# One explicit instruction order per engine in the attention stage of a decoder block

### What is the reference?

```python
x = x + attn(layernorm(x))            # 16 heads of 32, softmax by blocks of 128 keys
x = x + xattn(layernorm(x), ctx)      # energies q k^T from ctx, softmax, applied to layernorm(x)
x = x + ffn(layernorm(x))             # 8 experts; the first two have low-rank additions to each matrix

# attn, over key blocks j
m_ij = max(s); p = exp(s - m_ij); l_ij = sum(p)
m_new = maximum(m, m_ij); alpha = exp(m - m_new); beta = exp(m_ij - m_new)
l_new = alpha * l + beta * l_ij
out = alpha * l / l_new * out + beta * l_ij / l_new * (p @ v)

# ffn
mid = silu(x @ Wg + lowrank) * (x @ Wu + lowrank)
y = sum_e weights[e] * (mid_e @ (Wd_e + lowrank))
```

### What does the change do?

`PLAN`, `BANK`, `BEFORE` and `UNIT_SPLIT` go; TensorE, VectorE, ScalarE and GpSimd each get a written sequence of their own. Maxima are issued by halves, exponentials and weighting by heads. The low-rank products take their bank pair as an argument: numbers 8 and 10 use banks 2 and 3, the others 6 and 7. The functions themselves compute what they did. In the feed-forward part only the waits of the first two steps for their banks change. The core of the diff:

```diff
-def fix(p):                       # TensorE: bank[6 + half]; VectorE: banks[:, 6:8, :]
+def fix(p, dst):                  # TensorE: bank[dst + half]; VectorE: banks[:, src:src + 2, :]

 # VectorE, start of the units
-            maxima(0)
-            block_sums(0, 0)
-            block_sums(0, 1)
-            coefficients(0)
-            for k in range(QB):
-                values_weight_low(k)
-            maxima(1)
-            dve.wait_ge(wr_hi_made, 1)
-            dve.tensor_tensor(wr_lo...)
-            fill("V0")
-            fill("V1")
+            values_weight_low(0)
+            values_weight_low(1)
+            maxima(0, 0)
+            maxima(0, 1)
+            differences(0)
+            values_out(0, 6)
+            block_sums(0, 0)
+            block_sums(0, 1)
+            coefficients(0)
+            values_out(1, 7)
+            maxima(1, 0)
+            maxima(1, 1)
...
 # VectorE, the last pieces
-            for name in ("M1", "F8", "N1", "F9", "F10", "O1", "F11", "P1", "U1"):
-                fill(name)
+            first_stats(1, 0)
+            fix(7, 6)
+            first_norm(1)
+            fix(8, 2)
+            fix(9, 6)
+            second_stats(1, 1)
+            second_norm(1)
+            fix(10, 2)
+            own_low(1, 5)
+            fix(11, 6)

 # TensorE, from the first projections on
-            fill("K0")
-            fill("C0")
-            scores(0)
-            fill("C1")
-            fill("K1")
-            fill("Q1")
-            fill("V0")
-            scores(1)
-            fill("V1")
-            for n in range(NUNIT): ...
+            context(0, 6)
+            keys(0, 4, first)
+            context(1, 7)
+            keys(0, 4, second)
+            queries(1, 7)
+            keys(1, 6, first)
+            keys(1, 6, second)
+            scores(0)
+            values(0, 6, first)
+            values(0, 6, second)
+            values(1, 7, first)
+            values(1, 7, second)
+            pe.wait_ge(v_made, 1)
+            keys(2, 6, first)
+            scores(1)
+            keys(2, 6, second)
+            queries(2, 7)
+            turn_weighed(0, 0)
+            turn_weighed(0, 1)
...
+            turn_weighed(2, 0)
+            turn_weighed(2, 1)
+            turn_att(2, 6)
+            turn_att(3, 7)
+            pe.wait_ge(aT_made, 4)
+            fix(0, 6)
...
 # TensorE, the last pieces
+            fix(7, 6)
+            fix(8, 2)
+            fix(9, 6)
+            turn_own1(1, 4)
+            second_residual(1, 1)
+            cross(1, 1, first)
+            cross(1, 1, second)
+            fix(10, 2)
+            fix(11, 6)
+            turn_own(1, 5)
```

More of the change, by code:

```diff
@@ L325, in unit_low @@
                     .then_inc(lo_made[m], 1)
+            queries_weight_low(1)
             keys_weight_low(1)
-            queries_weight_low(1)
-            for k in range(QB, KB):
-                values_weight_low(k)
[L331 to L334, removed]
+            values_weight_low(2)
+            values_weight_low(3)
             keys_weight_low(2)
             queries_weight_low(2)
[L337 to L344, removed]
+            weigh(0, 0)
+            add_bias(0)
+            weigh(0, 1)
+            keys_weight_low(3)
+            weigh(0, 2)
+            weigh(0, 3)
+            weigh(1, 0)
+            weigh(1, 1)
+            queries_weight_low(3)
+            weigh(1, 2)
+            weigh(1, 3)
+            weigh(2, 0)
+            weigh(2, 1)
+            weigh(2, 2)
+            weigh(2, 3)
+            weigh(3, 0)
+            weigh(3, 1)
+            weigh(3, 2)
+            weigh(3, 3)
+            weigh(4, 0)
+            weigh(4, 1)
+            weigh(4, 2)
+            weigh(4, 3)
+            unit_low(0, 1)
+            weigh(5, 0)
+            weigh(5, 1)
+            unit_low(0, 0)
+            weigh(5, 2)
+            weigh(5, 3)
+            weigh(6, 0)
+            add_bias(1)
+            weigh(6, 1)
+            weigh(6, 2)
+            weigh(6, 3)
+            weigh(7, 0)
+            weigh(7, 1)
+            weigh(7, 2)
+            weigh(7, 3)
+            unit_low(1, 1)
+            unit_low(0, 2)
+            unit_low(1, 0)
+            unit_low(1, 2)
             for u in range(2, NU):
@@ L386, in context_out, with exponentials @@
                 act.activation(cqk[:, i, :], bank[src], ACT.Identity, bias=c_bias[:, i:i + 1]).then_inc(cqk_made, 1)
[L388 to L391, removed]
+            def exponentials(n, i):
+                act.wait_ge(neg_max_made, 2 * n + i // 2 + 1)
+                act.activation(e_tiles[:, HG * (n % 2) + i, :], bank[i], ACT.Exp, bias=neg_max_s[:, n % 2, i:i + 1]).then_inc(exp_made, 1)
             def gains(n):
@@ L479, in _ @@
+            inverse_deviation(3, 3, (var_made, 4), rstd_made)
             xT_high(0)
[L480 removed]
             xT_high(1)
[L482 removed]
             xT_high(2)
[L484 removed]
             keys_weight_high(0)
             xT_high(3)
[L487 removed]
+            queries_out(0, 5)
+            queries_weight_high(1)
             keys_weight_high(1)
[L489 removed]
@@ L490, in _ @@
-            fill("K0")
-            fill("C0")
-            exponentials(0, range(HG))
-            gains(0)
-            fill("C1")
-            for k in range(KB):
-                values_weight_high(k)
-            fill("K1")
-            fill("Q1")
-            keys_weight_high(2)
+            context_out(0, 6)
+            context_out(1, 7)
+            values_weight_high(0)
+            values_weight_high(1)
+            queries_out(1, 7)
+            values_weight_high(2)
+            values_weight_high(3)
@@ L500, in _ @@
+            keys_out(0, 4)
+            keys_out(1, 6)
+            keys_weight_high(2)
+            keys_weight_high(3)
+            exponentials(0, 0)
+            exponentials(0, 1)
+            exponentials(0, 2)
+            exponentials(0, 3)
+            gains(0)
             queries_weight_high(2)
-            exponentials(1, range(HG))
+            keys_out(2, 6)
+            exponentials(1, 0)
+            exponentials(1, 1)
+            exponentials(1, 2)
             gains(1)
-            keys_weight_high(3)
+            keys_first(0, 0)
@@ L504, in _ @@
+            exponentials(1, 3)
+            queries_out(2, 7)
+            keys_first(0, 1)
             queries_weight_high(3)
[L505 to L510, removed]
-                        fill(name)
[L512 to L524, removed]
@@ L525, in _ @@
-            for name in ("M1", "N1", "T1", "O1", "P1", "U1"):
-                fill(name)
+            exponentials(2, 0)
+            keys_first(0, 2)
+            keys_first(0, 3)
+            att_exp(0, 6)
+            att_exp(1, 7)
+            heads_out(0)
+            router_weights_high()
+            exponentials(2, 1)
+            exponentials(2, 2)
+            exponentials(2, 3)
+            keys_first(1, 0)
+            keys_first(1, 1)
+            keys_out(3, 6)
+            queries_out(3, 7)
@@ new lines, in _ @@
+            keys_first(1, 2)
+            gains(2)
+            keys_first(1, 3)
+            att_out(0, 6)
+            att_out(1, 7)
+            exponentials(3, 0)
+            exponentials(3, 1)
+            att_exp(2, 6)
+            att_exp(3, 7)
+            heads_out(1)
+            exponentials(3, 2)
+            exponentials(3, 3)
+            att_out(2, 6)
+            att_out(3, 7)
+            gains(3)
+            keys_first(2, 0)
+            keys_first(2, 1)
+            keys_first(2, 2)
@@ new lines, in _ @@
+            keys_first(2, 3)
+            keys_first(3, 0)
+            heads_out(2)
+            exponentials(4, 0)
+            exponentials(4, 1)
+            exponentials(4, 2)
+            keys_first(3, 1)
+            exponentials(4, 3)
+            keys_first(3, 2)
+            keys_first(3, 3)
+            unit_high(0, 1)
+            gains(4)
+            unit_high(0, 2)
+            keys_first(4, 0)
+            exponentials(5, 0)
+            exponentials(5, 1)
+            heads_out(3)
@@ new lines, in _ @@
+            exponentials(5, 2)
+            exponentials(5, 3)
+            keys_first(4, 1)
+            unit_high(0, 0)
+            unit_high(1, 1)
+            gains(5)
+            keys_first(4, 2)
+            keys_first(4, 3)
+            exponentials(6, 0)
+            exponentials(6, 1)
+            exponentials(6, 2)
+            exponentials(6, 3)
+            heads_out(4)
+            first_sum_out(0, 6)
+            keys_first(5, 0)
+            keys_first(5, 1)
+            inverse_deviation(4, 0, (own_var_made, 1), own_rstd_made)
@@ new lines, in _ @@
+            keys_first(5, 2)
+            keys_first(5, 3)
+            gains(6)
+            unit_high(1, 0)
+            own1_out(0, 7)
+            heads_out(5)
+            exponentials(7, 0)
+            exponentials(7, 1)
+            exponentials(7, 2)
+            exponentials(7, 3)
+            gains(7)
```

(328 more changed lines are left out.)

138 lines of the change are left out of this document (35 added, 103 removed).

### What did one profiled run look like?

The page is one execution under the profiler, slowest core; times in us unless marked ns, Lnnn a source line. Parts: engine busy times, 40 slices in busy tenths (PEclk is TensorE's granted clock), DMA queues, the critical chain, the costliest instruction groups (busy, mean ns, idle before and its releaser), DMA issues.

```text
span 305.5 us, 4636 instructions; the slowest of 8 cores (302.2 to 305.5 us)
## 1 busy us (share of the span) xinstructions
PE 261.1 (85%) x1750; PEld 206.5 (68%) x1750; DVE 167.4 (55%) x281; ACT 142.8 (47%) x264; POOL 127.8 (42%) x89
## 2 busy tenths in 40 slices
PE   1699949997488858978869998699999999999995
PEld 1565638474354333553459997599999999999994
DVE  3628581667769646742432478855574443535352
ACT  2437343366634382861043852446554555455230
POOL 0030958050505547692004463347676555665100
PEclk9999989999979995999978999999999999999999
DMA  7789960000002216135002205296968666772001
GB/s 182 214 302 218 318 221 1 3 0 0 2 0 59 80 47 161 28 112 137 0 2 70 70 2 123 83 239 178 246 176 261 175 178 206 207 194 82 2 0 69
DMA packets 28326, 35.51 MB, mean 116 GB/s; under 512 B 2448, under 2 KB 19472, under 8 KB 28304
## 3 DMA queue, kind: packets, MB, share of 16 engines
q1 hardware_dynamic: 28304, 35.22, 41.8%
HBM read 34.69 MB, written 0.52 MB: 115 GB/s over the span
## 4 chain that ended last, share of the span: by engine, by line
PE 63%; DVE 21%; ACT 9%; issue 4%; DMA 1%; ACTq 0%; SPq 0%; DVEq 0%
PE banks L1110 8%; PE banks L1115 8%; PE banks L1111 8%; PE banks L84 5%; PE banks L85 5%; PE banks L86 5%; DVE row_max L608 3%; DVE raw L653 3%; PE banks L915 3%; DVE sums L620 2%; PE banks L965 2%; PE banks L983 2%; ACT e_tiles L391 2%; ACT whi L448 2%; PE banks L856 2%
## 5 line engine op out<-in xcount | busy, mean ns | idle before, releaser
L324 POOL TENSOR_TENSOR wlo<-raw,whi 128x1024 fp32r<-128x1024 f32 x34 | 81.4, 2399 | 86.7 <-ACT whi L448 86.6
L1110 PE MATMUL banks<-own_both,whi 128*128 128x256 f32 x256 | 65.8, 289 | 4.3 <-DVE mid L828 3.6
L1111 PE MATMUL banks<-own_both,wlo 128*128 128x256 f32 x256 | 65.4, 287 | 0.0
L448 ACT ACTIVATE whi<-raw 128x1024 fp32r<-128x1024 f32 x48 | 50.3, 1055 | 9.0 <-DMA raw<-Wg 7.9
L1110 PEld LDWEIGHTS banks<-own_both,whi 128*128 128x128 f32 x256 | 49.9, 195 | 6.5 <-DVE mid L828 4.2
L1111 PEld LDWEIGHTS banks<-own_both,wlo 128*128 128x128 f32 x256 | 50.1, 196 | 1.1
L317 POOL TENSOR_TENSOR e_tiles<-e_tiles,coef 128x512 f32<-128x512 f32 x32 | 32.9, 1057 | 42.0 <-DVE coef L633 42.0
L1115 PE MATMUL banks<-own_both,whi 128*128 128x256 f32 x256 | 42.0, 287 | 0.0
L1115 PEld LDWEIGHTS banks<-own_both,whi 128*128 128x128 f32 x256 | 36.2, 196 | 0.0
L826 DVE TENSOR_TENSOR banks<-banks,e_tiles 128x256 f32<-128x256 f32 x32 | 13.7, 430 | 39.8 <-PE banks L1115 35.1
L391 ACT ACTIVATE e_tiles<-banks,neg_max_s 128x512 f32<-128x512 f32 x32 | 20.2, 684 | 26.7 <-DVE neg_max_s L611 26.5
(11 more groups left out here) (149 smaller groups left out, 390.3 us busy)
## 6 DMA issues: line engine op xcount, KB each, us to landing
raw<-Wg SPq DMA_DIRECT2D x16, 512.0 KB, 6.7
raw<-Wu SPq DMA_DIRECT2D x16, 512.0 KB, 7.9
raw<-Wd SPq DMA_DIRECT2D x16, 512.0 KB, 5.0
xall<-x SPq DMA_DIRECT2D x4, 256.0 KB, 4.8
w_q<-wq SPq DMA_DIRECT2D x4, 256.0 KB, 9.7
w_k<-wk SPq DMA_DIRECT2D x4, 256.0 KB, 10.0
w_v<-wvT SPq DMA_DIRECT2D x1, 1024.0 KB, 12.4
w_o<-w_outT SPq DMA_DIRECT2D x1, 1024.0 KB, 11.0
```

The source lines that it names most:

```text
L324: pool.tensor_tensor(unit_part(wlo[u % 3], m), raw_part(u, m), unit_part(whi[u % 3], m).bitcast(F32), ALU.subtract)\
L448: act.activation(unit_part(whi[u % 3], m), raw_part(u, m), ACT.Copy).then_inc(hi_made[m], 1)
L1110: pe.matmul(dst, hi[:, k, :], own_hi[:, k, :], start=k == 0, stop=False)
L1111: pe.matmul(dst, lo[:, k, :], own_hi[:, k, :], start=False, stop=False)
```

### How fast was the old version?

| | us |
|---|---|
| time, median of 2 runs | 306.72 (306.24 to 307.2) |
| the profiled execution | 307.27 |
| its span, slowest core (core 6) | 305.5 |
| spans of all cores | 302.2 to 305.5 |
| PE busy | 261.1 (85%) |
| DVE busy | 167.4 (55%) |
| ACT busy | 142.8 (47%) |
| POOL busy | 127.8 (42%) |

### What was predicted before the run?

The prediction followed TensorE in the attention stage and took only its idle time as winnable: 4 + 1 + 1.5 + 2 - 1 = 7.5 us, so 306.7 becomes 299.2, stated as 299.5 us, range 293.5 to 306.

### What happened to the run time?

The edit saved 10.1% of the run time.

| | before | after |
|---|---|---|
| time, median (us) | 306.72 | 275.75 (275.42 to 276.09, 2 runs) |
| ratio, 95% interval | | 0.899 (0.891 to 0.907) |
| profiled execution / its span (us) | 307.27 / 305.5 | 275.42 / 273.6 |
| PE busy (us) | 261.1 (85%) | 250.0 (91%) |
| granted clock at half, slowest core (us) | 20.5 | 3.4 |

The account below looks back on a forecast made before the run.

Parts of the forecast that it names:

- Scattered waits: Attention stage: finer pieces save 2 us of TensorE's scattered waits on copies and maxima, less 1 us for new stalls.
- TensorE's idle time as the whole gain: Whole change: the new order removes no matmul and no byte, so its gain can only be idle time; 7.5 us.
- The value copy behind the maxima: Keys of group 2: copying the first value block right behind the first unit's maxima removes a 4.0 us wait; 4 us.
- The turned context block: First low-rank pair: its 3.1 us wait for the last turned context block shrinks as that chain starts earlier; 1 us.
- The alternating banks and the moved addition: Last low-rank pairs: alternating banks 2/3 with 6/7 and the last addition behind the final normalisation save 1.5 us.
- The rival, later first scores that starve the middle: Middle units: fewer projections hide the softmax chain, returning 9 us, about 308 us; within 2% 0.38, slower by over 2% 0.05.

### Why was the prediction wrong?

The prediction had the sign and missed the size fourfold: 7.5 us forecast, 31 measured, and the time lies far below the range. The main cause of the 31 us is that TensorE stands idle 20.8 us less, 44.4 us before and 23.6 after, and 12.6 of these lie between the first and the last product of the attention weights with the values, the middle below.

**Scattered waits, 2 us more less 1 for new stalls: the step that failed.** This was the term for waits on copies and maxima. Before, TensorE was idle for 18.4 us of the middle, 3.1 of them in one wait that had a term of its own; the other 15.3 us came in pieces of at most 1.9 us and were priced at 2. After, 5.0 us of them are left: 10.3 us won where the sum had 1. With the clock and the work moved out of it (about 5 and 4 us), the middle fell from 83.0 to 61.5 us.

That this comes from the new order in that part, and not from the better start, is shown: with the new order from the third unit on alone, old start and all, the kernel took 285.6 us against 306.9, and the middle 61.5 us. The profile had the room for it: 6.5 us of 15 idle between 70 and 85 us, with VectorE busy 10.9 and ScalarE 10.4 of 15. No engine was full, so I read the stretch as bound by the order in which queues waited for one another; I had priced the named waits instead of the empty time.

Which queue: with most of TensorE's order of before put back in units 1 to 5, the kernel took 283.0 us, so that order is worth 5 to 7 us of the middle. The other 14 to 16 us stayed, with the order of VectorE, ScalarE and GpSimd and what was left of TensorE's new one. A simple rule on VectorE and ScalarE alone, bank-freeing copies between the halves of the next unit's work, took 6 us off the middle in the kernel before (302.2 us in all). How the rest splits among the engines, and between order and finer pieces, stays open.

**TensorE's idle time as the whole gain: wrong by the clock.** The prediction said that an order that removes no matmul can gain idle time only. TensorE's busy time fell too, by 11.1 us (261.1 to 250.0): the slowest core spent 20.5 us at the lower of its two clock levels (1.2 of 2.4 GHz) before and 3.4 us after. At the lower level matmuls of 512 columns start 0.43 us apart, at the upper 0.23 us. Half of the 17.1 us is 8.5 us that no term stood for. The "Terms" of "TensorE: Matmul & The Clock Gate" in the Trainium skill put the penalty at the throttled time times the share of the clock withheld; by that rule it is an estimate of 10.3 us before and 1.7 after. The trace agrees as far as it goes: busy time fell by these 8.5 us and 2.6 more. That idle time brings the clock down is shown at two places: with useless matmuls inside the 4.0 and 3.1 us waits, the granted clock behind them was 1.00 instead of 0.57 and 0.79.

**The value copy behind the maxima, 4 us: the wait right, the gain not its own size.** The wait is gone in the new kernel. But moving that copy alone took only 3 us off the time: behind it stood a second waiter, the low part of the next key weights in GpSimd's queue, for which TensorE still stood 2.1 us. The new order of the start on all engines moves both: alone it took the kernel from 306.9 to 299.0 us and the first product from 57.7 to 48.9 us. TensorE's idle time ahead of that product fell by 6.4 us.

**The turned context block, 1 us of 3.1: wait right, sum low.** That wait is 0.8 us after, 2.3 less; it lies in the middle.

**The alternating banks and the moved addition, 1.5 us: about right, though the stretch hides it.** From the last product to the feed-forward part the length hardly moved, 15.9 and 15.6 us, but TensorE's idle time in it fell by 1.8 us (4.2 to 2.4). The new order filled the room with work from the middle: five low-rank pairs stand behind the last product instead of four, with a turning and a projection. With the alternation undone the stretch took 20.5 us and the kernel 284.7. "Perfetto Trace Analysis" in the Trainium skill, under "Matmuls", says to rotate independent matmul groups through different banks so that emptying one overlaps the next; the 4.9 us here agree.

**The rival, later first scores that starve the middle: didn't happen.** They came 3.5 us later (25.9 against 22.4), not 6, and the first product 8.9 us earlier. The kernel with the old start and its early scores had the same middle, 61.5 us.

### What carries over to other kernels?

Where no engine is full and TensorE idles in many small pieces, price the whole idle time of the stretch (18.4 us here), not its named waits, and add the half-clock time beside it. A fixed template, one place per piece and whole units as grains, can cost more than any single wait in it (12.6 us of idle time here, against 3.1); an order written for each engine got that back. An edit that looks idle in the net (bank alternation here, 0.3 us of length) may be what another move rests on: undo it in the new kernel before calling it worthless, and compare idle time and not only the length of a stretch that took work in.

### What did the runs show of the hardware?

Waits shorter than the two longest were also followed by half clock. Before, waits of 1.0, 1.3, 0.3 and 1.9 us fell between 109.1 and 116.1 us, TensorE was busy 3.5 of the 8 us from 108 to 116, and the clock went to half at 115.0, within the last of the waits:

```profile
108.00:112.00 4.00, 2.25 (x12) 1.07 (x12) 1.05 (x1) 3.93 (x8) 0.89 (x1) 1.00 0.00 0
112.00:116.00 4.00, 1.25 (x8) 0.84 (x8) 3.01 (x4) 2.44 (x6) 3.95 (x2) 0.88 0.68 131
116.00:120.00 4.00, 3.94 (x13) 1.73 (x14) 1.36 (x6) 0.60 (x1) 3.21 (x4) 0.50 0.83 213
```

A wait need not be followed by it: with the value copy moved alone, all eight cores had the same wait of 2.1 us near 39 us, and the clock fell within 2 us of its end on cores 5 to 7 and stayed up on the other five.

The stretches at half clock in before and after were all 3.4 or 6.8 us long. After, only one of 3.4 us was left on seven cores, in the feed-forward part, and none on the eighth, whose span was 269.9 us against 272.1 to 273.6.

At the very start the clock column reads 1.00, but the matmuls run at the lower pace. Matmuls of one line and shape in before, at 11 us and at 29 us (start, duration):

```profile
10.65 0.41 PE L869 MATMUL banks<-xT_hi,wq_lo 128*128 128x256 f32 x1
28.64 0.28 PE L869 MATMUL banks<-xT_hi,wq_lo 128*128 128x256 f32 x1
```

One matmul of this shape starts 0.21 us behind another at first and 0.12 us later on. The trace's clock records begin at 19.4 us before and at 15.9 us after, and the pace rises there. TensorE was busy 9.8 us ahead of that point before and 7.6 after, so about 1 us of the unexplained fall in busy time is an estimate for this.
